# Attention with two heads in opposite partition halves, on 64-row tiles of TensorE

**Trace summary.** How to read it: one execution, slowest core, us unless ns; L and a number is a source line. 1 busy time by engine, 2 the same in 40 slices (tenths; PEclk the granted TensorE clock), 3 DMA queues, 4 the chain that set the end, 5 groups by cost and what they waited for, 6 DMA issues and landing times. The chain is left out here.

```text
span 3156.6 us, 54122 instructions
## 1 busy us (share of the span) xinstructions
PE 2785.0 (88%) x15972; PEld 1990.6 (63%) x15972; DVE 1795.0 (57%) x3247; ACT 1409.4 (45%) x2732; POOL 463.9 (15%) x411
## 2 busy tenths in 40 slices
PE   6699999999999999857854786899999999999980
PEld 5455555555555555446743565688888888888870
DVE  5566666666666666357764646433454555555443
ACT  3255666666566666524431101322354444445430
POOL 0100000000000000037664262610000000000007
PEclk9789999999999999968876995899999999999995
DMA  4411121111111111010002004301133223323315
GB/s 166 138 22 22 21 31 21 21 21 21 21 27 25 21 21 21 6 54 13 13 6 27 0 0 190 114 33 50 38 113 138 101 100 120 130 100 110 129 45 152
DMA packets 95401, 189.82 MB, mean 60 GB/s; under 512 B 10760, under 2 KB 67960, under 8 KB 92048
## 3 DMA queue, kind: packets, MB, share of 16 engines
q1 hardware_dynamic: 72608, 155.31, 17.6%
q0 software_dynamic: 6144, 16.79, 1.7%
q10 hardware_dynamic: 16496, 16.26, 1.5%
HBM read 123.78 MB, written 53.48 MB: 56 GB/s over the span
## 5 line engine op out<-in xcount | busy, mean ns | idle before, releaser
L581 DVE TENSOR_REDUCE maxes<-ps_m 128x1 f32<-128x512 f32 (+3 forms) x1280 | 733.1, 602 | 385.2 <-PE ps_m L688 197.0
L645 ACT ACTIVATE probs<-ps_s 128x512 f32<-128x512 f32 (+1 forms) x1280 | 644.7, 549 | 448.8 <-PE ps_s L705 218.4
L705 PE MATMUL ps_s<-q_stack,k_stack 128*128 128x512 f32 (+1 forms) x1280 | 550.9, 434 | 5.1 <-ACT probs L645 4.9
L685 PE MATMUL ps_m<-k_stack,q_stack 96*128 96x512 f32 (+3 forms) x1280 | 514.4, 406 | 25.6 <-DMA k_stack<-q_k_hi 25.1
L705 PEld LDWEIGHTS ps_s<-q_stack,k_stack 128*128 128x128 f32 x1280 | 246.2, 193 | 296.2 <-ACT probs L645 254.9
L1940 ACT ACTIVATE moe_silu<-ex_ps_g 42x512 f32<-42x512 f32 (+1 forms) x248 | 147.9, 596 | 441.0 <-PE ex_ps_u L136 323.3
L721 PE MATMUL ps_o<-probs,v_stack 128*32 128x512 f32 (+1 forms) x2560 | 339.4, 562 | 0.5 <-ACT probs L645 0.5
L1893 DVE TENSOR_TENSOR moe_h<-moe_silu,ex_ps_u 128x512 f32<-128x512 f32 x217 | 149.2, 688 | 280.8 <-ACT moe_silu L1940 280.8
L134 PE MATMUL ex_ps_y<-moe_dnh,moe_hh 42*128 42x256 f32 x992 | 305.6, 308 | 0.1
L685 PEld LDWEIGHTS ps_m<-k_stack,q_stack 96*128 96x128 f32 x1280 | 253.8, 198 | 50.0 <-issue 25.3
L135 PE MATMUL ex_ps_y<-moe_dnl,moe_hh 42*128 42x256 f32 x992 | 279.8, 282 | 0.0
(11 more groups left out here) (241 smaller groups left out, 4807.2 us busy)
## 6 DMA issues: line engine op xcount, KB each, us to landing
moe_up<-in_w_up SPq DMA_DIRECT2D x24, 1898.0 KB, 7.4
moe_dn<-in_w_down SPq DMA_DIRECT2D x24, 896.0 KB
slots_in<-moe_zero SPq DMA_DIRECT2D x23, 512.0 KB, 5.0
moe_rows<-slots_in SPq DMA_DIRECT2D x23, 512.0 KB, 8.2
slots_out<-moe_y ACTq DMA_DIRECT2D x23, 512.0 KB, 4.4
q_k_hi<-qkh SPq DMA_DIRECT2D x8, 1024.0 KB, 4.2
q_k_lo<-qkl SPq DMA_DIRECT2D x8, 1024.0 KB, 6.5
q_stack<-q_k_hi SPq DMA_DIRECT2D x64, 128.0 KB
```

Of the source, the lines that this page charges most:

```text
L581: dve.reduce_max(maxes[:, i, c:c + 1], ps_m[:, (u + x) % 3, 0:w], AX.X).then_inc(max_used, PER_MAX)
L645: act.activation(probs[:, t % (2 * TPC), q0:], ps_s[:, (u + t) % 3, q0:], ACT.Exp, scale=SCALE)\
L685: mm = pe.matmul(ps_m[:, (u + x) % 3, 0:w], q_st[u][0:MROW, i * P:(i + 1) * P], k_st[u][0:MROW, c * CT:c * CT + w], start=True, stop=not d ...
L705: mm = pe.matmul(out[:, q0:], k_st[u][:, kt * P:(kt + 1) * P], q_st[u][:, c * CT + q0:(c + 1) * CT], start=True, stop=diag < 0)
```

**Timings so far.**

- time, median of 3 runs: 3155.49 us (3153.98 to 3157.46)
- span of the profiled execution: 3156.6 us
- busy: TensorE, its weight loads: 2785.0 us, 1990.6 us
- busy: VectorE, ScalarE, GpSimd: 1795.0 us, 1409.4 us, 463.9 us

**Task.**

```python
logits = jnp.einsum('bqhd,bkhd->bhqk', q, k)        # 2 batches, 16 heads, 2048 x 2048, hd = 16
causal_mask = jnp.triu(jnp.ones((s, s), bool), 1)
logits = jnp.where(causal_mask, -jnp.inf, logits) * scale
att = jax.nn.softmax(logits, axis=-1)
out = jnp.einsum('bhqk,bkhd->bqhd', att, v).reshape(b, s, d)
return out @ out_w + out_b
```

**Patch.** Even heads live in partitions 0 to 63 of their stacks, odd heads in 64 to 127; the maximum's rows move from row 96 to rows 48 and 49 of the half. The stacks go from three to two, each holding two heads, and are no longer zeroed. A score matmul reads 48 or 50 rows from row 0 or 64. A step issues a score matmul of head n-1, one of head n, then the masks of both. A mask is two matmuls on 64 rows. A score tile on the diagonal starts at its own first column instead of at 0 or 256. `times_v` comes after a group's four tiles instead of before the fourth, ScalarE's `copy_o` and `high` a group later, and the loops over heads are unrolled.

```diff
-    c[:, C_MASK_QK:C_MASK_QK + P] = np.where(i[None, :] > i[:, None], MASKED, 0)
-    c[:, C_MASK_KQ:C_MASK_KQ + P] = MASKED
-    c[:, C_MASK_KQ + P:C_MASK_KQ + 2 * P] = np.where(i[:, None] > i[None, :], MASKED, 0)
+    for h in range(2):
+        row = i % HALF + h * HALF
+        c[:, C_HALVES + h * P:C_HALVES + (h + 1) * P] = row[:, None] == i[None, :]
+        c[:, C_MASK + h * P:C_MASK + (h + 1) * P] = np.where(i[None, :] > row[:, None], MASKED, 0)
+        c[:, C_MASK + (2 + h) * P:C_MASK + (3 + h) * P] = np.where(row[:, None] > i[None, :], MASKED, 0)
...
-TILES_OF = [(c, kt, 0 if kt < c * TPC + 2 else CT // 2) for c in range(4) for kt in range((c + 1) * TPC)]
+TILES_OF = [(c, kt, max(kt - c * TPC, 0) * P) for c in range(4) for kt in range((c + 1) * TPC)]
 
...
-PER_MAX = 2
 HEADS = BATCH * H
 STACK = 3 * HD
-MROW = 96
+SCORED = STACK + 2
+HALF = P // 2
...
-        q_st = [sb(f"q_stack{u}", [P, SEQ], FR) for u in range(3)]
-        k_st = [sb(f"k_stack{u}", [P, SEQ], FR) for u in range(3)]
+        q_st = [sb(f"q_stack{u}", [P, SEQ], FR) for u in range(2)]
+        k_st = [sb(f"k_stack{u}", [P, SEQ], FR) for u in range(2)]
...
+        def home(n):
+            return n // 2 % 2, HALF * (n % 2)
+
...
-                for st in (q_st[0], k_st[0], q_st[1], k_st[1], q_st[2], k_st[2]):
-                    dve.tensor_copy(st[:, :].rearrange("p (c t) -> p c t", t=CT),
-                                    zeros[:, :].rearrange("p (o t) -> p o t", o=1).broadcast_to([P, SEQ // CT, CT]))\
-                       .then_inc(zeroed, 1)
-
-                def maximum(n, u, x):
+
...
-                def scores_for_max(n, u, x):
+                def scores_for_max(n, x):
                     i, c, w = MAXES[x]
+                    u, at = home(n)
                     diagonal = (i + 1) * P == c * CT + w
-                    pe.wait_ge(max_used, upto(n, NT * PER_MAX, (x - 2) * PER_MAX) + START)
-                    mm = pe.matmul(ps_m[:, (u + x) % 3, 0:w], q_st[u][0:MROW, i * P:(i + 1) * P],
-                                   k_st[u][0:MROW, c * CT:c * CT + w], start=True, stop=not diagonal)
-                    if diagonal:
-                        mm = pe.matmul(ps_m[:, (u + x) % 3, w - P:w], g.ident_bf[:, :], g.mask_bf[:, 0:P],
-                                       start=False, stop=True)
-                    mm.then_inc(max_ps, 1)
+                    if n * NT + x >= 3:
+                        pe.wait_ge(max_used, n * NT + x - 2 + START)
+                    mm = pe.matmul(ps_m[:, (n + x) % 3, 0:w], q_st[u][at:at + STACK, i * P:(i + 1) * P],
+                                   k_st[u][at:at + STACK, c * CT:c * CT + w], start=True, stop=not diagonal)
+                    if not diagonal:
+                        mm.then_inc(max_ps, 1)
+
+                def mask_for_max(n, x):
+                    i, c, w = MAXES[x]
+                    rows = slice(home(n)[1], home(n)[1] + HALF)
+                    if (i + 1) * P == c * CT + w:
+                        out = ps_m[:, (n + x) % 3, :]
+                        pe.matmul(out[:, w - P:w], g.halves_bf[rows, 0, :], g.mask_bf[rows, 0, :],
+                                  start=False, stop=False)
+                        pe.matmul(out[:, w - HALF:w], g.halves_bf[rows, 1, :], g.mask_bf[rows, 1, HALF:],
+                                  start=False, stop=True).then_inc(max_ps, 1)
 
...
-                def scores(n, u, t):
+                def scores(n, t):
                     c, kt, q0 = TILES_OF[t]
-                    out, diag = ps_s[:, (u + t) % 3], kt - c * TPC
+                    u, at = home(n)
+                    diagonal = kt >= c * TPC
                     pe.wait_ge(mrow_in[c], n * 32 + 32 + START)
-                    pe.wait_ge(p_ready, upto(n, NT, t - 2) + START)
-                    mm = pe.matmul(out[:, q0:], k_st[u][:, kt * P:(kt + 1) * P], q_st[u][:, c * CT + q0:(c + 1) * CT],
-                                   start=True, stop=diag < 0)
-                    if diag >= 0:
-                        w = P * (1 + diag % 2)
-                        mm = pe.matmul(out[:, q0:q0 + w], g.ident_bf[:, :], g.mask_bf[:, 3 * P - w:3 * P],
-                                       start=False, stop=True)
-                    mm.then_inc(s_ps, 1)
-
-                def times_v(n, u, q):
-
+                    if n * NT + t >= 3:
+                        pe.wait_ge(p_ready, n * NT + t - 2 + START)
+                    mm = pe.matmul(ps_s[:, (n + t) % 3, q0:], k_st[u][at:at + SCORED, kt * P:(kt + 1) * P],
+                                   q_st[u][at:at + SCORED, c * CT + q0:(c + 1) * CT], start=True, stop=not diagonal)
+                    if not diagonal:
+                        mm.then_inc(s_ps, 1)
+
+                def mask_scores(n, t):
+                    c, kt, q0 = TILES_OF[t]
+                    rows = slice(home(n)[1], home(n)[1] + HALF)
+                    if kt >= c * TPC:
+                        out = ps_s[:, (n + t) % 3, :]
+                        pe.matmul(out[:, q0:q0 + HALF], g.halves_bf[rows, 0, :], g.mask_bf[rows, 2, 0:HALF],
+                                  start=False, stop=False)
+                        pe.matmul(out[:, q0:q0 + P], g.halves_bf[rows, 1, :], g.mask_bf[rows, 3, :],
+                                  start=False, stop=True).then_inc(s_ps, 1)
+
...
                     for q in range(GROUPS):
                         for r in range(TPC):
-                            if r == TPC - 1 and q and last is not None:
-                                times_v(last, (u + 2) % 3, q - 1)
-                            if r == TPC - 1 and q == 0 and before_last is not None:
-                                times_v(before_last, (u + 1) % 3, GROUPS - 1)
-                            if last is not None:
-                                scores(last, (u + 2) % 3, q * TPC + r)
-                            if n is not None:
-                                scores_for_max(n, u, q * TPC + r)
-                        if q == 0 and last is not None:
-                            turn(last, 3, 0 if before_last is None else before_last)
-                        if q in TURN_AT and n is not None:
-                            turn(n, TURN_AT[q], 0 if before_last is None else before_last + 1)
+                            if before:
+                                scores(n - 1, q * TPC + r)
+                            if now:
+                                scores_for_max(n, q * TPC + r)
+                            if before:
+                                mask_scores(n - 1, q * TPC + r)
+                            if now:
+                                mask_for_max(n, q * TPC + r)
+                        if q and before:
+                            times_v(n - 1, q - 1)
+                        if q == 0 and old:
+                            times_v(n - 2, GROUPS - 1)
+                        if q == 0 and before:
+                            turn(n - 1, 3, max(n - 2, 0))
+                        if q in TURN_AT and now:
+                            turn(n, TURN_AT[q], max(n - 1, 0))
```

More of the change, by code:

```diff
@@ L28 @@
 C_IDENT = 0
-C_MASK_QK = 128
-C_MASK_KQ = 256
-C_SEL = 512
+C_HALVES = 128
+C_MASK = 384
+C_SEL = 896
 SELW = 18
[L33 to L42, removed]
+C_NEG_TAU = 920
+C_TAU_MASK = 924
+C_STEP = 956
+C_SAME_S = 988
+C_SAME_G = 1004
+C_UPPER = 1012
+C_LEFT = 1140
+C_LIMITS = 1148
+C_TILE = 1156
+C_END = 1188
 def host_constants():
@@ L420 @@
 TURN_AT = {3: 0, 4: 1, 7: 2, GROUPS: 3}
-O_AT = {CHUNK_END[c] + 1: c for c in range(4)}
+READ_TURNED_AT = {at + 1: c for at, c in TURN_AT.items()}
+O_AT = {CHUNK_END[c] + 2: c for c in range(4)}
 SUMS_AT = {5: 0, 6: 1, 8: 2, GROUPS + 1: 3}
 NORMALISE_AT = 2
-PER_MAX = 2
 HEADS = BATCH * H
 STACK = 3 * HD
-MROW = 96
+SCORED = STACK + 2
+HALF = P // 2
 SCALE = HD ** -0.5
@@ L468, in phase_attention @@
         ones_r = sem("att_ones_r")
-        stack_in = [sem(f"stack_in{u}") for u in range(3)]
+        stack_in = [sem(f"stack_in{u}") for u in range(4)]
         v_in = sem("att_v_in")
         mrow_in = [sem(f"mrow_in{c}") for c in range(4)]
-        zeroed = sem("att_zeroed")
-        zero_rows = sem("att_zero_rows")
         max_ps = sem("max_ps")
@@ L486, in phase_attention, with load_stacks @@
         fin_used = sem("fin_used")
[L488 to L494, removed]
+        def home(n):
+            return n // 2 % 2, HALF * (n % 2)
+        def load_stacks(sp, n):
+            if n >= 4:
+                sp.wait_ge(s_ps, (n - 3) * NT + START)
             b, h = batch_head(n)
@@ L497, in load_stacks, with load_mrow @@
             t = ds(b * SEQ, SEQ)
[L498 to L503, removed]
+            u, at = home(n)
+            first, second, third = (slice(at + j * HD, at + (j + 1) * HD) for j in range(3))
+            for dst, src in ((q_st[u][first, :], g.q_k_hi[rows_q, t]), (q_st[u][second, :], g.q_k_hi[rows_q, t]),
```

(158 more changed lines are left out.)

23 lines of the change are left out of this document (13 added, 10 removed).

**After the run.** Run time went up by 1.0%.

The changed kernel takes 3196.9 us (median of 20 runs, 3155.2 to 3226.3) against 3155.9 us (20 runs, 3153.0 to 3158.1): a ratio of 1.0102, 95% interval 1.0084 to 1.0119. The ratio compares fast runs alone: seven of the 20 of the changed kernel, more than 1.5% above its fastest, are left out of it. The changed kernel is 1% slower; 2910 us, 8% faster, had been predicted. The profiled execution has a span of 3180.0 us.

A forecast was written before the change was run, and what follows sets the result against it. The prediction took TensorE to bound attention: 32 heads x 7.4 us = 237 us saved, plus about 5 us at the start, took 3155.9 us to a forecast of 2910 us, range 2820 to 3010 us.

The forecast's parts named there:

- attention is bound by TensorE: Attention stage, 150 to 1300 us: TensorE busy for 1145 of 1150 us, about 35.9 us for each of 32 heads.
- what a head saves the kernel saves: Stages follow one another, so 7.4 us saved in each of 32 attention heads takes 237 us off the kernel.
- TensorE's 28.5 us of a head: Attention after the change: TensorE would need about 28.5 us a head, down from about 35.9 us.
- VectorE's 23.8 us: Attention: VectorE has 23.8 us of work a head, not far below TensorE's expected 28.5 us.
- The clock: Attention, 150 to 1300 us: TensorE's granted clock was read as 0.99 in the kernel before.
- neighbouring matmuls in opposite halves run together: Score matmuls of a step's two heads overlap: 16.2 us a head falls to 8.8 us, saving 7.4 us.
- the wider ones of the pairs: Paired score matmuls of unequal widths cost the wider one: about 38 x 0.23 = 8.8 us a head.
- the masks cost nothing more: Attention masks become two short matmuls each, but run in halves: roughly no change.
- The 5 us at the start: Start of the kernel: zeroing copies of 1.21 us each no longer hold up the first loads, saving about 5 us.
- The strongest way to the other side: Attention: halves do not overlap, further mask matmuls add about 0.8 us a head, giving 3180 us; chance of slower 0.10.

**Why the prediction was wrong.**

The main cause of the measured outcome is the new order of the work, which makes TensorE wait once its score matmuls overlap. With the whole order of the kernel before put back in the changed kernel, and all else of the change kept, it took 2987.1 us, 0.9461 of the time before; as it was written it took 3196.9 us, 1.0102 of it. The rest of the change thus won 5.4% of the time before, and the order lost 6.4%. The same new order in the kernel before, whose score matmuls do not overlap, cost 0.3% (3166.2 us): it is the two together that lose the time.

- **That attention is bound by TensorE, and that what a head saves the kernel saves**, was right for the kernel before (1145 of 1150 us busy). It was carried over to the kernel after, and that is the step that failed. The prediction set TensorE's 28.5 us of a head beside VectorE's 23.8 us and took the larger, and so put TensorE's waits at nothing. They cost 4.0 us a head. It never laid out who waits for whom in the new order, though the diff shows it.
- **What the new order does.** Four pairs of score tiles, one of each head, are issued in a burst, of which only three have free buffers; the fourth waits for ScalarE's first exponential. Then come 1.0 us of product with the values, and often the sums of its four 32-column tiles, without new score tiles, and ScalarE runs dry (idle for 1.41 us in one group, up to 604.17 us). At the start of each 512 queries the product also waits up to 0.5 us for the copy of the last result, which stands behind two exponentials. From 400 to 900 us TensorE lost 29.4 us at the fourth tile and 21.1 us at the copy. In the old order the product comes ahead of the fourth pair, while ScalarE and VectorE still have up to three full buffers, and the copy is done behind the group before: no wait was seen from 400 to 900 us. A head at the full clock took 34.77 us in the one and 30.76 us in the other: 4.0 x 28 = 112 us in the 28 heads that were measured.
- **Product and copy belong together.** With the product alone moved back, the kernel took 3331.9 us: TensorE reached it sooner and waited up to 1.3 us for the copy. The copy alone was not moved back in a run, and with it went ScalarE's and VectorE's splitting of the turned maxima in two parts (`high`, `low`), whose own share is not shown.
- **The clock.** The prediction took 0.99 as given. After the change it was 0.93 from 400 to 900 us, and heads took up to 41.1 us; the mean was 36.66 instead of 34.77 us, which is 1.9 x 28 = 53 us. With the 112 us of waits that is 165 of the 196 us between the profiled executions in the new and in the old order; the rest lies ahead of these 28 heads and behind them. The last step, scores of one head in one half, ran at 0.50 with TensorE busy for 42 of 43 us. With the score matmuls on 64 rows of a half instead of 48 or 50, and about the same waits, the clock was 0.98 and the kernel took 3141.4 us. With all heads in one half it was 0.50 throughout and the kernel took 4132.4 us. With both halves and no waits it was 1.00 in the body of the stage. So there the waits cost twice: as idle time, and by what the clock did. The last step is no matter of waits alone: with the old order and 48 or 50 rows its clock was 0.51 from 1142 to 1162 us, with TensorE busy for 19.6 of 20 us; with 64 rows in the new order it was 0.51 too; with the old order and 64 rows it was 1.00.
- **That neighbouring matmuls in opposite halves run together** was right: they start within 0.01 us of each other. This agrees with the Trainium skill, TensorEngine Tiling (Array Packing), section Key Properties, by which matmuls of different tiles can execute in parallel. Charging each start the time to the next, over 28 heads, scores took 21.0 us a head before and 11.4 us in the changed kernel with the old order: 9.6 us saved, where 7.4 us were forecast. (By the prediction's own terms it would have been 7.1 us: 70 x 0.23 is 16.1 us, and the wider ones of the pairs add up to 39.25 tile widths, 9.0 us, not to 38.)
- **That the masks cost nothing more** was wrong: 64 short matmuls a head instead of 32 took 4.5 us instead of 1.8. A term that the prediction does not have, the sums with the turns (the transposes of the maxima), went from 3.7 to 5.0 us. Four turns had cost 0.1 us to the next start and now cost 0.8 us; the first group of the sums now uses 32, 64, 96 and 128 rows in turn. With the product (10.1 and 9.9 us) this makes 36.7 us a head before and 30.8 us after. So without any wait a head saves 5.9 us, not 7.4, which is 1.5 x 28 = 42 us less in 28 heads. The other four heads and the start, where some steps have only one head and nothing to pair, saved 7 us, where 7.4 x 4 + 5 = 35 us were counted. So even without waits the forecast would have been 77 us too low; 2987 us lies in its range.
- **The 5 us at the start** did not come: the loads of the first head were issued 4.6 us earlier (129.97 against 134.54 us), but the first score matmul came 2.3 us later than before, released by the one-row copies of ones, which now stand behind the loads of two heads in the queue.
- **The strongest way to the other side** was named as halves that do not overlap (3180 us). Its number came near the result by luck: the halves did overlap, and the time went elsewhere.

What stays open: which part of the 53 us of clock is due to the idle time and which to the 48 and 50 rows. The runs show that in the body of the stage either one removed brings the clock up, and that in the last step it took both, not how the chip weighs them. The 2.7 us of masks were read from the trace and not taken away in a run.

**What to carry to other kernels.**

When the engine that bounds a stage is made faster, redraw the order of its queue against the buffers before summing: here a burst of four tiles on three buffers, followed by work that fills none, starved the readers and then waited for them, though the same order had cost next to nothing while that engine was slow. Move an instruction together with all that it waits for; here half of a good order was worse than none of it. And look at the granted clock of each stretch beside the busy share: one does not follow from the other.

**What the runs showed of the hardware that was not expected.**

- TensorE busy for 460 of 460 us, and granted 0.50, for as long as all score matmuls lay in the lower 64 rows of the array (in between, the products and sums used up to 128 rows). 512 columns then took 0.43 us from start to start, against 0.23 us in the kernel before at 1.00.
- Score matmuls on all 64 rows of a half, the further rows zeroed, cost no more time than on 48 or 50 (in the old order, with TensorE busy for 500 of 500 us, heads took 30.76 us with them and 30.77 us without). In the new order they raised the clock from 0.93 to 0.98 between 400 and 900 us, and in the last step of the old order from 0.51 to 1.00.
- Two matmuls on opposite halves started within 0.01 us of each other and took 0.23 us for both from one pair to the next where nothing held them up (for example 621.89 to 622.12 us); a mask of two short matmuls on 64 rows cost 4.5 / 32 = 0.14 us, one on 128 rows 1.8 / 32 = 0.06 us. A turn, a matmul on 128 rows, cost 0.03 us to the next start among score matmuls on 96 and 128 rows, and 0.20 us among those on 48 and 50 rows of a half.
